# A graph network's last node update, moved from the node pass into the graph steps

**Profile.** How to read it: one execution, slowest core, us unless ns; L and a number is a source line. 1 busy time by engine, 2 the same in 40 slices (tenths; PEclk the granted TensorE clock), 3 DMA queues, 4 the chain that set the end, 5 groups by cost and what they waited for, 6 DMA issues and landing times. The chain is left out here.

```text
span 5773.5 us, 60888 instructions
## 1 busy us (share of the span) xinstructions
PE 4122.0 (71%) x13293; PEld 2040.4 (35%) x13293; DVE 4012.2 (69%) x6524; ACT 2646.9 (46%) x4710; POOL 4101.5 (71%) x3995
## 2 busy tenths in 40 slices
PE   0049999888888799978997998899889951114541
PEld 0024454444444344434443444344344420001110
DVE  7779999888888777757775777677655555555431
ACT  2357777666666555545554555455433322220000
POOL 6767777776773477767776776777577757774777
PEclk9999999999999899999998999999999975555565
DMA  7854445666665444434443444455456643232321
GB/s 224 286 191 160 158 163 183 203 188 198 202 197 182 151 134 133 131 105 126 129 130 105 129 130 124 127 155 154 136 143 161 157 114 80 77 80 72 90 87 46
DMA packets 710172, 828.64 MB, mean 144 GB/s; under 512 B 166274, under 2 KB 366407, under 8 KB 709949
## 3 DMA queue, kind: packets, MB, share of 16 engines
q1 hardware_dynamic: 578013, 699.37, 37.5%
q0 software_dynamic: 129872, 125.48, 11.9%
q10 hardware_dynamic: 2064, 1.32, 0.1%
HBM read 417.10 MB, written 412.51 MB: 144 GB/s over the span
## 5 line engine op out<-in xcount | busy, mean ns | idle before, releaser
L439 POOL DMA_INDIRECT g_step<-f_rows,lab_i x1536 | 1585.7, 1032 | 574.7 <-issue 466.9
L1427 PE MATMUL step_p_w<-step_gT,wT 128*128 128x512 f32 x1176 | 607.0, 598 | 6.2 <-ACT step_wb L1466 6.2
L1518 DVE COPY_PREDICATED step_p_m<-step_mask,step_wb 128x512 f32<-128x512 uint8 x588 | 411.6, 700 | 250.3 <-ACT step_wb L1466 243.5
L793 POOL DMA_INDIRECT nd_g<-h_and_label,src_i x392 | 424.2, 1082 | 192.4 <-issue 114.6
L785 POOL DMA_INDIRECT nd_xg<-in_x,dst_i x392 | 451.1, 1151 | 139.2 <-issue 139.2
L812 POOL DMA_INDIRECT h_and_label<-slot,lab_at x392 | 422.1, 1077 | 147.8 <-issue 130.0
L439 POOL DMA_INDIRECT typed_g<-h_rows,lab_i x392 | 383.6, 979 | 153.8 <-issue 119.2
L439 POOL DMA_INDIRECT logits_g<-h_rows,lab_i x392 | 372.0, 949 | 152.1 <-issue 119.2
L2062 POOL DMA_INDIRECT out<-attend_o,last_i x392 | 382.9, 977 | 135.0 <-issue 119.1
L1466 ACT ACTIVATE step_wb<-step_p_w,bias 128x512 f32<-128x512 f32 x588 | 402.0, 684 | 109.7 <-PE step_p_w L1427 105.5
L1008 ACT ACTIVATE nd_zg<-nd_p_z,bias 128x512 f32<-128x512 f32 x392 | 268.3, 684 | 300.8 <-PE nd_p_z L874 297.7
(11 more groups left out here) (304 smaller groups left out, 10089.2 us busy)
## 6 DMA issues: line engine op xcount, KB each, us to landing
f_rows<-nd_ro SPq DMA_DIRECT2D x294, 256.0 KB
step_mask<-masks SPq DMA_DIRECT2D x392, 160.0 KB
h_rows<-nd_cen SPq DMA_DIRECT2D x98, 512.0 KB
step_fT<-f_turned SPq DMA_DIRECT2D x196, 256.0 KB
f_turned<-step_fn SPq DMA_DIRECT2D x147, 256.0 KB, 2.2
f_rows<-step_rows SPq DMA_DIRECT2D x147, 256.0 KB, 3.6
h_and_label<-nd_hx SPq DMA_DIRECT2D x49, 528.0 KB, 4.5
f_rows<-nd_h SPq DMA_DIRECT2D x49, 512.0 KB, 3.1
```

Of the source, the lines that this page charges most:

```text
L439: nc.gpsimd.indirect_dma_start(out=g[:, c % RING, j, :], out_offset=None, in_=table, in_offset=bass.IndirectOffsetOnAxis(ap=idx[:, 8 * c + ...
L793: nc.gpsimd.indirect_dma_start(out=g[:, c % RING, j, :], out_offset=None, in_=m.ht, in_offset=bass.IndirectOffsetOnAxis(ap=m.src_i[:, 8 * ...
L1427: pe.matmul(p_w[:], lhsT=m.wT[:, WK + k, :], rhs=gT[:, h], start=True, stop=True).then_inc(s_w, 1)
L1518: nc.vector.copy_predicated(p_m[h][:], mask[:, h, k + 1], wb[:, k - 1]).then_inc(s_sel, 1)
```

**Old kernel.**

| what | value |
|---|---|
| time, median of three runs | 5785.98 us (5784.45 to 5786.95) |
| the profiled execution: its time, its span | 5775.32 us, 5773.5 us |
| TensorE busy in the span | 4122.0 us (71%) |
| VectorE busy | 4012.2 us (69%) |
| ScalarE busy | 2646.9 us (46%) |
| GpSimd busy | 4101.5 us (71%) |
| label scatters (line 812) | all 392 between 320 and 920 us |
| labelled gathers (line 793) | 5 of 392 before 920 us, the last at 1820.72 us |
| first gather for step 0 (line 835) | 1928.84 us, after 106.76 us of waiting |
| the four steps, roughly | 1.98 to 4.15 ms |

**Computes.**

```
h = relu(layernorm(x))
for step in range(4):
    a    = segment_sum((h @ W[type] + b[type])[src], dst)      # zero for nodes without edges
    r, z = sigmoid(a @ w_ir + h @ w_hr + ..), sigmoid(a @ w_iz + h @ w_hz + ..)
    n    = tanh(a @ w_in + b_in + r * (h @ w_hn + b_hn))
    h    = (1 - z) * n + z * h
x = x + h
h = relu(layernorm(x))
```

**Patch.**

1. The node pass does three updates instead of four, in six slots per pair. The third result goes to memory turned (`f3n`). The row sums of `x` are kept (`xsum`). The parts of the chunk's sum are put into other slots. `TURN` stays 24.
2. Each graph step takes 25 or 24 of the 98 groups through the fourth update, adds `x`, centers it and stores the result, beside its 49 chunks.
3. In the steps every product with a two-block weight is now two matmuls of 64 x 64 blocks: `straight` for the gates, `crossed` for the messages, which land in the other half; so the gathered tiles are filled in swapped order.
4. Loads of masks and states in the steps have four buffers instead of two. The programs of the steps are written as cycles of two chunks and one group.

```diff
+def straight(pe, out, weights, rows, start, stop):
+    for at in (slice(0, D), slice(D, P)):
+        mm = pe.matmul(out[at], lhsT=weights[at, at], rhs=rows[at], start=start, stop=stop)
+    return mm
+
+def crossed(pe, out, weights, rows):
+    for at, to in ((slice(0, D), slice(D, P)), (slice(D, P), slice(0, D))):
+        mm = pe.matmul(out[to], lhsT=weights[at, at], rhs=rows[at], start=True, stop=True)
+    return mm
...
-                out=g[:, c % RING, j, :], out_offset=None, in_=table,
+                out=g[:, c % RING, j ^ swap, :], out_offset=None, in_=table,
...
+ORDER = ((0, 0), (0, 1), (2, 0), (2, 1), (1, 0), (1, 1))
...
             def body(j, summing):
-                for q in range(8):
+                for q in range(6):
...
+GROUPS_OF = ((0, 25), (25, 24), (49, 25), (74, 24))
...
+            def node_z(k):
+                if live(k, groups):
+                    pe.wait_ge(s_nrg, k + 1)
+                    straight(pe, p_r, m.wT[:, HZ], nf[:, k % 2], True, True).then_inc(s_nz, 1)
+
+            def rows_and_x(to, f, by, k):
+                pe.matmul(to[:], lhsT=m.ident[:], rhs=nx[:, k % 2], start=True, stop=False)
+                for b in range(4):
+                    mm = pe.matmul(to[:, b * P:(b + 1) * P], lhsT=f[:, b * P:(b + 1) * P], rhs=by[:], start=False, stop=b == 3)
+                return mm
...
+            for s in range(cycles):                # TensorE
+                more_messages(2 * s - 2, 3)
+                node_center(s - 1)
+                turn_rows(2 * s - 1)
+                node_rows(s - 1)
+                z_of_f(2 * s - 2)
+                more_messages(2 * s - 1, 1)
+                first_messages(2 * s - 1)
+                r_of_f(2 * s - 2)
+                more_messages(2 * s - 1, 2)
+                r_of_a(2 * s - 2)
+                turn_back(2 * s - 3)
+                n_of_f(2 * s - 2)
+                more_messages(2 * s - 1, 3)
+                n_of_a(2 * s - 2)
+                node_r(s)
+                turn_rows(2 * s)
+                node_n(s)
+                node_z(s)
+                z_of_a(2 * s - 2)
+                first_messages(2 * s)
+                more_messages(2 * s, 1)
+                r_of_f(2 * s - 1)
+                n_of_f(2 * s - 1)
+                r_of_a(2 * s - 1)
+                more_messages(2 * s, 2)
+                z_of_f(2 * s - 1)
+                n_of_a(2 * s - 1)
+                turn_back(2 * s - 2)
+                z_of_a(2 * s - 1)
...
+            for s in range(cycles):                # VectorE
+                multiply(2 * s - 4)
+                finish(2 * s - 4)
+                node_subtract(s - 1)
+                node_multiply(s - 1)
+                argument(2 * s - 3)
+                node_finish(s - 1)
+                argument_and_a(2 * s - 3)
+                choose(2 * s - 2, 1)
+                choose(2 * s - 2, 2)
+                subtract(2 * s - 3)
+                multiply(2 * s - 3)
+                choose(2 * s - 2, 3)
+                sum_messages(2 * s - 2)
+                finish(2 * s - 3)
+                node_take_centered(s - 1)
+                choose(2 * s - 1, 1)
+                choose(2 * s - 1, 2)
+                argument(2 * s - 2)
+                argument_and_a(2 * s - 2)
+                choose(2 * s - 1, 3)
+                sum_messages(2 * s - 1)
+                node_argument(s)
+                subtract(2 * s - 2)
```

More of the change, by code:

```diff
@@ L520, in loop_twice, with pair_of, number, item @@
         turned(j, j < SUMMED)
-FIRST, SECOND = range(2)
-def slot(k):
-    return k % 2, k // 4, k // 2 % 2
+ORDER = ((0, 0), (0, 1), (2, 0), (2, 1), (1, 0), (1, 1))
+def pair_of(j, t):
+    return j - 2 if t == 2 else j - 1
+def number(j, t):
+    if is_below(j, 2):
+        return t
+    if is_last(j, NI + 2):
+        return 3 * j - 4
+    return 3 * j - 4 + (0, 2, 1)[t]
+def item(j, q, back):
+    return (j, q - back) if q >= back else (j - 1, q - back + 6)
+def is_live(at):
+    return live(pair_of(at[0], ORDER[at[1]][0]), NI)
+def one_before(at):
+    for back in range(1, 12):
+        prev = item(*at, back) if back <= 6 else item(at[0] - 1, at[1], back - 6)
+        if is_live(prev):
+            return prev
+    return None
 def nodes_and_sum(nc, m):
@@ L720, in body @@
                         load_sum(b, b)
-                store_rows(two, FIRST, 1, 1)
+                store_rows((j - 1, 3))
+                if live(j, NI) and not is_below(j, 1):
+                    sp.wait_ge(s_tin, 2 * j)
+                    settle(sp, s_tick)
+                    load_f0(j)
+                if summing:
+                    store_x1(window(j, -1), 1)
+                    store_f0_rows(window(j, -2), 0)
+                store_rows((j - 1, 4))
                 if summing:
                     store_f0_turned(window(j, -2), 0)
+                store_rows((j - 1, 5))
@@ L724, in body @@
+                store_rows((j, 0))
+                if summing:
+                    store_x1(window(j, 0), 0)
                     store_f0_rows(window(j, -1), 1)
-                    store_x1(window(j, 0), 0)
-                store_rows(one, FIRST, 0, 0)
-                store_rows(two, SECOND, 0, 0)
+                store_rows((j, 1))
+                store_f3(j, 0)
                 if summing:
                     store_f0_turned(window(j, -1), 1)
-                store_rows(one, FIRST, 0, 1)
@@ L840, in _, with free, gates @@
         def _(pe):
[L841 to L845, removed]
+            def free(s, prev):
+                if prev is not None:
+                    t, u = ORDER[prev[1]]
+                    pe.wait_ge(s[u], number(prev[0], t) + 1)
+            def gates(at):
+                j, (t, u) = at[0], ORDER[at[1]]
+                n = number(j, t)
+                if t == 0:
+                    pe.wait_ge(s_f0, 2 * (j - 1) + u + 1)
@@ L868, in gates @@
[L868 to L874, removed]
@@ L906, in turn_in @@
[L906 to L915 removed]
+                elif t == 1:
+                    pe.wait_ge(s_f[u], number(j, 0) + 1)
+                    f = fT[:, 0, u]
+                else:
+                    pe.wait_ge(s_f[u], number(j - 1, 1) + 1)
+                    f = fT[:, 1, u]
@@ new lines, in gates @@
+                prev = one_before(at)
+                free(s_r, prev)
+                pe.matmul(p_r[:], lhsT=m.wT[:, HR, :], rhs=f, start=True, stop=True).then_inc(s_gr[u], 1)
+                if not is_below(n, 1):
+                    pe.wait_ge(s_pre[u], n)
+                pe.matmul(p_n[u][:], lhsT=m.wT[:, HN, :], rhs=f, start=True, stop=True).then_inc(s_gn[u], 1)
+                free(s_z, prev)
+                pe.matmul(p_z[:], lhsT=m.wT[:, HZ, :], rhs=f, start=True, stop=True).then_inc(s_gz[u], 1)
@@ new lines, in turn_out, with uses @@
+            def turn_out(at):
+                j, (t, u) = at[0], ORDER[at[1]]
+                pe.wait_ge(s_f[u], number(j, t) + 1)
+                free(s_ro, one_before(at))
+                settle(pe, s_tick)
+                turn(pe, p_out, fT[:, t, u], m.ident[:]).then_inc(s_to[u], 1)
+            def uses(j, summing):
+                out = []
+                for q in range(6):
+                    b = q // 3
+                    if q == 0 and live(j - 1, NI):
+                        out.append((q, s_f0, 2 * j))
+                    if q == 3 and live(j, NI):
+                        out.append((q, s_f0, 2 * j + 1))
+                    if summing and q % 3 == 1 and live(window(j, b - 2), C):
+                        out.append((q, s_fc, window(j, b - 2) + 1))
+                    if summing and q % 3 == 2 and live(window(j, b), C):
+                        out.append((q, s_x1, window(j, b) + 1))
+                return out
@@ new lines, in taken, with turn_in @@
+            def taken(j, q, summing):
+                here = [(s, n) for k, s, n in uses(j, summing) if k < q]
+                if not here:
+                    if is_below(j, 1):
+                        return
+                    before = TURN <= j - 1 < SUMMED if isinstance(j, int) else summing
+                    here = [(s, n) for k, s, n in uses(j - 1, before)]
+                if here:
+                    pe.wait_ge(*here[-1])
+            def turn_in(j, i, u, summing):
+                if u == 0:
+                    pe.wait_ge(s_f0r, 16 * i + 16)
+                taken(j, (3, 0)[u], summing)
@@ new lines, in difference, with subtract @@
+            def difference(u, summing):
+                return dif[:, u] if summing else p_s[u][:]
+            def subtract(at, summing):
+                j, (t, u) = at[0], ORDER[at[1]]
+                n = number(j, t)
+                f = fT[:, t - 1, u] if t else f0T[:, u, :]
+                dve.wait_ge(s_cand[u], n + 1)
+                if not is_below(n, 1):
+                    dve.wait_ge(s_f[u], n)
+                nc.vector.tensor_tensor(difference(u, summing), f, cand[:, t, u], ALU.subtract).then_inc(s_chg[u], 1)
@@ L1230, in body @@
```

(215 more changed lines are left out.)

777 lines of the change are left out of this document (359 added, 418 removed).

**Outcome.** New time over old: 0.9817, so faster.

The time is 5679.03 us (median of four runs, 5677.88 to 5683.42) against 5785.35 us for the kernel before on the same chip: a ratio of 0.9817, with an interval of 0.9800 to 0.9834. The change makes the kernel 106 us faster.

| stretch, by GpSimd's requests | before, us | after, us | difference |
|---|---|---|---|
| start to the first labelled gather | 914.2 | 880.2 | -34.0 |
| from there to the last labelled gather | 906.6 | 878.7 | -27.9 |
| from there to the first gather inside step 0 | 171.5 | 173.6 | +2.1 |
| the four steps, to the first gather of the next stage | 2180.6 | 2142.8 | -37.8 |
| the rest, which the change doesn't touch | 1600.7 | 1606.4 | +5.7 |

What follows compares the result with a forecast made beforehand. GpSimd's requests were taken to set the pace of labelled gathers and steps, with TensorE under 22 us a cycle if products overlap. 5786 - 113 + 59 gave about 5732 us, 8 in 10 between 5620 and 5970 us.

Steps and rivals of the forecast that it cites:

- A quarter fewer updates in the pass without sums buys waiting, not time: Node pass without sums: TensorE's work shrinks, but the first labelled gather still comes around 913 us, so no time is gained.
- The node pass ends 113 us earlier: Node pass with sums: faster iterations return 78 us of GpSimd's non-issue idle time, lighter VectorE some 25, the tail 10.
- The tail behind the labelled gathers 10 us shorter: End of the node pass, after the labelled gathers: lighter VectorE load shortens it by 10 us.
- Dearer gathers in the steps, 59 us back: Graph steps: busier VectorE and DMA make gathers dearer, 0.6 us a cycle, 98 times, 59 us lost.
- TensorE decides: Graph steps: if straight and crossed products overlap, a cycle of two chunks fits under 22 us.
- the forecast of 6220 us for that case: Graph steps, strongest way to the slower side: products do not overlap, a cycle needs 27 us, time about 6220 us.
- the 27 us forecast: Graph steps without overlap: a cycle takes 25 whole products of 0.86 us plus about 5.5 us of turns and centering.

Runs made afterwards that it cites:

- these three runs: The changed kernel, 5679.03 us; the same with differences in SBUF in the pass without sums, 5692.66 us; the kernel before with its second norm on slivers, 5643.34 us.

**Why the prediction was right in its direction, and where it failed.**

**The main cause of the 106 us.** GpSimd writes requests almost without a stop through the node pass and the graph steps, before and after, and the change made these requests cheaper: 2883.1 us became 2748.6 us in the profiles, 134.5 us less, in four groups with unchanged numbers of requests. About 35 us of it went into new waiting. Which requests are dear is seen in the traces. Counting these groups and the 32 gathers ahead of the steps, 812 of 2744 requests took over 1.05 us before, and 453 after. In each trace all of these but one began while VectorE ran an operation with both inputs in SBUF. Of the requests that began under such an operation 811 of 969 were dear before and 452 of 819 after; why the share fell is left open. Four label scatters of the kernel before, and the operations of VectorE under which they began:

```profile
507.31 1.96 POOL L812 DMA_INDIRECT h_and_label<-slot,lab_at  x1 [0.30 <-issue]
509.58 0.97 POOL L812 DMA_INDIRECT h_and_label<-slot,lab_at  x1 [0.30 <-issue]
510.86 0.97 POOL L812 DMA_INDIRECT h_and_label<-slot,lab_at  x1 [0.30 <-issue]
512.14 1.47 POOL L812 DMA_INDIRECT h_and_label<-slot,lab_at  x1 [0.30 <-issue]
```

```profile
507.22 1.21 DVE L1170 TENSOR_TENSOR nd_xo<-nd_xb,bias 128x1024 f32<-128x1024 f32 x1
...
508.95 0.73 DVE L1118 SCALAR_TENSOR_TENSOR nd_pre<-nd_p_n,bias,nd_rg 128x512 f32<-128x512 f32 x1
...
510.83 0.68 DVE L1140 TENSOR_TENSOR nd_p_s<-nd_p_s,nd_zg 128x512 f32<-128x512 f32 x1
...
512.09 0.68 DVE L1133 TENSOR_TENSOR nd_p_s<-nd_fT,nd_cand 128x512 f32<-128x512 f32 x1
```

The first and the last operation read two tiles in SBUF, the two between read one in PSUM (`nd_p_n`, `nd_p_s`). The sum with the bias (line 1170) and the centering (line 1166) of the second norm, which left the node pass, lay under 39 of the 812. Summed over the requests that began under those two, the time above the usual 0.94 to 0.97 us is 48 us.

That the place of VectorE's operands alone moves the time is shown by one edit to the changed kernel: with the difference of an update moved from PSUM into SBUF in the first part of the node pass, so that two more of its operations have both inputs there, the scatters rose from 1.010 to 1.070 us, the first labelled gather came 25 us later and the kernel took 22 us more. The Trainium skill, "SBUF — State Buffer", section "Who interferes with whom", states that a VectorE instruction with two SBUF inputs contends with a GpSimd instruction that reads SBUF; this run agrees with it.

**A quarter fewer updates in the pass without sums buys waiting, not time.** So the prediction had it, because the labelled gathers start only after all label scatters. Half right. TensorE does stand waiting there, busy for 43.69 us of the last 100, and the first labelled gather still sets the start of the sums. But it came at 880.2 instead of 914.2 us. I had counted VectorE's lighter load for the labelled gathers only, not for the scatters ahead of them: 34 us.

**The node pass ends 113 us earlier: 78 us of waits returned, 25 us of cheaper gathers, 10 us of tail.** It ended 60 us earlier, and 34 of these are the ones just named. The labelled gathers did become cheaper, by 37 us. The step that failed is that faster iterations would return the 78 us for which GpSimd waits for labels before these gathers. These waits grew to 113 us, since the iterations did not get faster: 36 chunks in 700 us before and after. The sum with `x` now stands one slot after the turned `x` enters TensorE's only buffer for it, behind operations of the next update on VectorE, and TensorE idles for 4.9 us per chunk. Shown by moving just the joining of a chunk's halves and that sum to right behind the scan: 42 chunks in 700 us, waits for labels of under 1 us, and 143 us off the time. I had looked at how much work an iteration loses, not at what the new slots make it wait for.

**The tail behind the labelled gathers 10 us shorter.** It stayed: 171.5 and 173.6 us, for the same reason. With the sum moved it fell to 124.4 us.

**Dearer gathers in the steps, 59 us back, as VectorE gets busier.** Wrong in sign. VectorE went from 72 to 91% busy in step 1, and the gathers became cheaper, 1.032 to 1.006 us; this is 39.8 us and the whole gain of the steps, 37.8 us. VectorE's busy share is not the price of a request; which of its operations a request meets is. In step 1, by the trace, requests over 1.05 us fell from 96 to 62 of 392. Before, 52 of them began under the predicated copy and 44 under the joining of a chunk's halves, both with two inputs in SBUF; after, 27 and 15, and 20 under the update of the added groups. Whether the new order of the programs or a mere shift in phase made the gathers meet these operations less often is not tested.

**TensorE decides, and the two kinds of product, laid on different 64 x 64 blocks of the array, overlap.** Right. A gate and a message product pass in 0.91 us together where one takes 0.86. (The rows of the last stage, from which I read the overlap, set 1.91 us from start to start against a duration of 2.07 us; this pair is the cleaner evidence.) With the message products put on the same blocks as the gates the kernel took 6231 us, beside the forecast of 6220 us for that case. That closeness is partly luck: a cycle of two chunks took 24.6 to 26.2 us within the steps and not the 27 us forecast, and the node pass gained 64 us there and not 113. With the groups' arithmetic left out of the steps the kernel took 37 us less, 16 to 26 of them in cheaper gathers, so the arithmetic does mostly hide under the gathers.

The forecast, 5732 us, lay 53 us above the time. That it came so near is partly luck, since two errors pulled opposite ways: the node pass gained 53 us less than forecast, and the steps came out about 97 us better.

**What to carry to other kernels.**

When work leaves a loop, look for the buffer with one owner and count the operations that now stand between its fill and its release; a shorter loop with a new wait runs no faster. Where one engine writes requests without a stop, its cost per request is the quantity to watch, and the other engines' operands can be part of it: in the kernel before, label scatters that began under a VectorE operation with two SBUF inputs took 1.2 to 2.0 us on the mean, by operation, and all others 0.97 us. Weights of two 64 x 64 blocks can be laid on the two diagonals of the array, so that two products of different kinds pass in nearly the time of one.

**What the runs showed of the hardware.**

Four 64 x 64 blocks, two products that write two PSUM tiles from two SBUF tiles, passed in 0.91 us, against 0.86 us for one whole product: hardly any cost for the second one.

After the idle gap of 4.87 us a product of 128 x 512 took 1.92 us and not 1.02, at a granted clock of 0.50 (1.2 GHz, the lower level) from 1422 to 1425 us. The mean granted clock from 1500 to 1600 us was 0.84 against 0.93 before: taking work away from TensorE made part of its remaining work slower.

The same 392 scatters cost 1.010 us with VectorE 74% busy and differences in PSUM, 1.070 us at the same share with differences in SBUF, and 1.071 us with differences in PSUM at 87%. In these three runs 36, 89 and 97 of the scatters took over 1.05 us, and every one of them began while VectorE ran an operation with both inputs in SBUF; the scatters that began under another operation, or under none, took 0.97 us. So it is the operation under way at a request's start, and not VectorE's busy share, that goes with a dear request.
